# K and V projections split over two row tiles of 64, with the audio turned by plain matmuls

## The edit

The 256 dimensions of audio and of the K and V weights are stored as four groups of 64 instead of two of 128. Row tile 0 (partitions 0 to 63) holds the keys 0 to 832 and row tile 1 the keys 768 to 1600, so that a matmul of K or V contracts over 64 rows, and two matmuls for different keys are issued alternately, one for each row tile, into two side banks. K becomes 4 paired units of 24 matmuls (384 to 418 columns), V 6 paired units of 24 and one single unit of 12 matmuls (256 columns). ScalarE copies two tiles after each pair. The audio is turned by ordinary float32 matmuls with the identity as the moving operand, 64 dimensions at a time, each into the upper or lower half of a bank's partitions: 52 a batch instead of 26 transposes. The side units are spread over the steps anew; the steps 19, 37, 47 and 51 have none. In the set-up, the K and V weights are turned in the same way, VectorE takes the statistics of the second batch between two K units, and eight units of the second batch (`EARLY`) run before the first scores. In the last batch each step is mixed in the next step, not in pairs. The audio's buffer has two tiles instead of three, and the residual is loaded straight into `result`.

The core of the diff:

```diff
-WHOLE = 3
+WHOLE = 2
+LOW_CHUNKS = SC // 2
+GROUPS = D // TILE
+WIDE = P * LOW_CHUNKS + SLAST + SLAST % 2
+K_EDGES = ((0, 384, 768), (0, 418, WIDE))
+KPIECES = 2
+PAIRED = ("K", "V")
+PRODUCTS = [(g, a, b) for g in range(GROUPS) for a, b in ((0, 0), (0, 1), (1, 0))]
...
-    1: "XT0 XT1", 3: "O3- QT0", 5: "XT2 XT3", 7: "A0- XT4", 9: "XT5 QP0", 11: "QP1 ", 13: "XT6 K0",
-    15: "K1", 17: "O0 K2", 19: "K3", 21: "F0-", 23: "F1-",
-    25: "V0 V1", 27: "V2 V3", 29: "O1 V4", 31: "V5 V6", 33: "V7", 35: "V8", 37: "V9",
-    39: "K4", 41: "K5", 43: "O2 K6", 45: "K7", 47: "V10", 49: "V11", 51: "V12",
+    1: "XT0", 3: "O3- QT0", 5: "XT1", 7: "A0- XT2", 9: "XT3 QP0", 11: "XT4 XT5", 13: "K0",
+    15: "XT6", 17: "O0 QP1", 18: "XT7", 20: "K1", 21: "F0-", 23: "V0", 25: "F1-", 27: "V1", 29: "O1",
+    31: "V2", 33: "V3", 35: "V4", 39: "K2", 41: "V5", 43: "O2", 45: "K3", 49: "V6",
...
+EARLY = {"XT0": 39, "QT0": 40, "XT1": 41, "XT2": 43, "XT3": 45, "QP0": 46, "XT4": 48, "XT5": 50}
...
+def side_banks(order, banks):
+
+    places, single, pair = {}, 0, 0
+    for at in order:
+        if UNITS[at][1] in PAIRED:
+            places[at] = (pair, pair + 1)
+            pair = (pair + 2) % banks
+        else:
+            places[at] = (single,)
+            single = (single + 1) % banks
+    return places
...
+LAST_MIXES = {}
+for k in range(STEPS):
+    LAST_MIXES.setdefault((k + (2 if k > 0 and k % SC == 0 else 1)) % STEPS, []).append(k)
+LAST_MIXED_COPY = {SC * (q + 1) % STEPS: q for q in range(QUADS)}
...
+        def k_piece(index, par):
+
+            half, piece = divmod(index, KPIECES)
+            lo, hi = K_EDGES[par][piece], K_EDGES[par][piece + 1]
+            to = P * LOW_CHUNKS * par + lo
+            return half, lo, hi, slice(to, min(to + hi - lo, S))
+
+        def v_chunk(index, par):
+
+            c = index + LOW_CHUNKS * par
+            return c, P if c < SC - 1 else SLAST
+
+        def v_sides(index):
+
+            return (0, 1) if index < LOW_CHUNKS else (1,)
...
+        def xt_columns(index):
+
+            part, g = divmod(index, GROUPS)
+            return g, 4 * P * part, 4 * P if part == 0 else WIDE - WIDE % 2 - 4 * P - SLAST % 2
...
-        def project(out, stationary, moving):
-
-            products = [(i, a, b) for i in range(DC) for a, b in ((0, 0), (0, 1), (1, 0))]
-            for at, (i, a, b) in enumerate(products):
-                mm = nc.tensor.matmul(out, stationary(a, i), moving(b, i),
-                                      start=(at == 0), stop=(at == len(products) - 1))
-            return mm
-
-        def weight_bank(n):
-
-            return (found[:, 1, :], found[:, 2, :], scores[:, 0, :], scores[:, 1, :])[n]
+        def project(outs, stationary, moving):
+
+            for at, (g, a, b) in enumerate(PRODUCTS):
+                for par, out in outs:
+                    mm = nc.tensor.matmul(out, stationary(par, a, g), moving(par, b, g),
+                                          start=(at == 0), stop=(at == len(PRODUCTS) - 1))
+                    if at == len(PRODUCTS) - 1:
+                        yield mm
...
+            def turn(out, of, unity):
+
+                return nc.tensor.matmul(out, of, unity, start=True, stop=True)
...
+                if n < 2:
+                    for g in range(GROUPS):
+                        for o in range(DC):
+                            first = D * (g % 2) + P * o
+                            for par in range(2):
+                                mm = turn(weight_banks(n)[g // 2][half_rows(par), first:first + P],
+                                          w_in[:, n, o, TILE * g:TILE * (g + 1)], ident[:, :])
...
+            def paired(kind, index, n, at):
+
+                banks = side_bank(at, n)
                 if kind == "V":
-                    c, rows = index, P if index < SC - 1 else SLAST
...
+                    outs = [(par, banks[par][0:v_chunk(index, par)[1], 0:D]) for par in v_sides(index)]
+                    ends = project(
+                        outs,
+                        lambda par, a, g: (audio_hi, audio_lo)[a][half_rows(par), g, P * index:P * index + v_chunk(index, par)[1]],
+                        lambda par, b, g: (w_hi, w_lo)[b][half_rows(par), 1, g, :])
...
+                    outs = [(par, banks[par][:, 0:k_piece(index, par)[2] - k_piece(index, par)[1]]) for par in range(2)]
+                    ends = project(
+                        outs,
+                        lambda par, a, g: (w_hi, w_lo)[a][half_rows(par), 0, g, P * half:P * (half + 1)],
+                        lambda par, b, g: (audio_hi, audio_lo)[b][half_rows(par), g, k_piece(index, par)[1]:k_piece(index, par)[2]])
+                for mm in ends:
+                    mm.then_inc(full[kind], 2 // len(outs))
...
+                if kind == "XT":
+                    g, first, width = xt_columns(index)
+                    pe.wait_ge(normed, SC * n + (LOW_CHUNKS + 4 if first == 0 else SC))
+                    dims = slice(TILE * g, TILE * (g + 1))
+                    for j in range(first // P, min(first // P + 4, LOW_CHUNKS)):
+                        for par in range(2):
+                            mm = turn(side[half_rows(par), P * j - first:P * (j + 1) - first],
+                                      audio[:, j + LOW_CHUNKS * par, dims], ident[:, :])
+                    if first > 0:
+                        for par in range(2):
+                            mm = turn(side[half_rows(par), width - SLAST:width],
+                                      audio[0:SLAST, SC - 1, dims], ident[0:SLAST, 0:SLAST])
...
+                    act.wait_ge(full["K"], 2 * (PER["K"] * n + index + 1))
+                    if n == 0 and index == KPIECES:
+                        act.wait_ge(bias_stored, DMA)
+                    if n > 0:
+                        act.wait_ge(k_low, 2 * (PER["K"] * n + index))
+                    for par in range(2):
+                        half, _, _, to = k_piece(index, par)
+                        width = to.stop - to.start
+                        if n == 0:
+                            nc.scalar.activation(parts_of_k(n, half)[:, 0, to], banks[par][:, 0:width], ACT.Copy)\
+                                .then_inc(k_high, 1)
+                        else:
+                            nc.scalar.activation(k_whole[:, par, 0:width], banks[par][:, 0:width], ACT.Copy)\
+                                .then_inc(taken["K"], 1)
...
+                    for par in v_sides(index):
+                        c, rows = v_chunk(index, par)
+                        nc.scalar.activation(v_rows[0:rows, n % 2, c, :, 0:HD],
+                                             banks[par][0:rows, 0:D].rearrange("p (h d) -> p h d", d=HD),
+                                             ACT.Copy, scale=mask_t[0:rows, c, n:n + 1])\
+                            .then_inc(taken["V"], 2 // len(v_sides(index)))
...
+            def second_statistics():
+
+                dve.wait_ge(normed, SC)
+                for c in range(SC):
+                    statistics(1, c)
+                    if c > 0:
+                        aggregate(1, c - 1)
+                aggregate(1, SC - 1)
+                add_eps(1)
```

More of the change, by code:

```diff
@@ L128, with mixes, mixed_copy @@
 MIXED_COPY = {2 * -(-SC * (q + 1) // 2) % STEPS: q for q in range(QUADS)}
+LAST_MIXES = {}
+for k in range(STEPS):
+    LAST_MIXES.setdefault((k + (2 if k > 0 and k % SC == 0 else 1)) % STEPS, []).append(k)
+LAST_MIXED_COPY = {SC * (q + 1) % STEPS: q for q in range(QUADS)}
+def mixes(b, k):
+    if k == 0:
+        return [(b - 1, step) for step in (LAST_MIXES if b == B else MIXES)[k] if 0 <= b - 1 < B]
+    return [(b, step) for step in (LAST_MIXES if b == B - 1 else MIXES).get(k, ()) if 0 <= b < B]
+def mixed_copy(b, k):
+    if k == 0:
+        return (b - 1, QUADS - 1) if 0 <= b - 1 < B else None
+    q = (LAST_MIXED_COPY if b == B - 1 else MIXED_COPY).get(k)
+    return (b, q) if q is not None and 0 <= b < B else None
 SCORE_BANKS, FOUND_BANKS, SIDE_BANKS = 2, 3, 2
+PLACES = side_banks(range(len(UNITS)), SIDE_BANKS)
+FIRST_PLACES = side_banks(FIRST_UNITS, SIDE_BANKS + SCORE_BANKS)
 HALVES = 2 * STEPS
@@ L138, with steps_of, last_side_use @@
 Q_DMAS = 2 * len(Q_ROWS)
-def first_slot(at):
-    return FIRST_UNITS.index(at) % (SIDE_BANKS + SCORE_BANKS)
 def last_first_unit(slot, at=None):
     before = FIRST_UNITS if at is None else FIRST_UNITS[:FIRST_UNITS.index(at)]
-    return [first for first in before if first_slot(first) == slot][-1:]
+    return [first for first in before if slot in FIRST_PLACES[first]][-1:]
+def steps_of(kind):
+    return 2 if kind in PAIRED else 1
+def last_side_use(at, bank, b):
+    for back in range(0, 2):
+        for n in range(at - 1 if back == 0 else len(UNITS) - 1, -1, -1):
+            if bank in PLACES[n] and 0 <= b - back + UNITS[n][3] < B:
+                return n, -back
+    return None
 def last_use(entries, at, banks, b):
@@ L309, in side_units, with bank_of, half_rows @@
```

(127 more changed lines are left out.)

152 lines of the change are left out of this document (72 added, 80 removed).

## What the kernel has to compute

```python
a = _layer_norm(audio_kv, ln_gamma, ln_beta)            # (8, 1601, 256)
Q = (hidden_states @ Wq.T)   ...                        # (8, 256, 256) -> 16 heads of 16
K = (a @ Wk.T)               ...
V = (a @ Wv.T)               ...
scores = einsum('bhtd,bhsd->bhts', Q, K) * HEAD_DIM ** -0.5
scores = where(mask, scores, -inf)
attn = softmax(scores, axis=-1)
out = einsum('bhts,bhsd->bhtd', attn, V)
return hidden_states + tanh(gate) * (out @ Wo.T)
```

## Where the time went without the edit

| | |
|---|---|
| time, median of 3 runs | 845.02 us (843.91 to 849.67) |
| the profiled execution | 845.68 us, span 843.9 us |
| PE busy | 808.9 us, 96% of the span |
| VectorE, ScalarE, GpSimd busy | 637.0 us (75%), 588.8 us (70%), 344.0 us (41%) |
| chain of waits | PE 87%, VectorE 8%, ScalarE 2% |
| the K and V projections (line 360) in that chain | 18% |
| from 300 to 400 us | PE 99.68, VectorE 80.12, ScalarE 75.30 us busy, granted clock 1.00 |
| first scores | at 77.5 us |
| one batch | 95.4 us (the same K unit starts at 340.11 and at 435.49 us) |
| from 760 to 780 us, in the last batch | PE 18.69 us busy, granted clock 0.74 |

### Profiler output for the unedited kernel

How to read it: one execution, slowest core, us unless ns; L and a number is a source line. 1 busy time by engine, 2 the same in 40 slices (tenths; PEclk the granted TensorE clock), 3 DMA queues, 4 the chain that set the end, 5 groups by cost and what they waited for, 6 DMA issues and landing times.

```text
span 843.9 us, 19953 instructions
## 1 busy us (share of the span) xinstructions
PE 808.9 (96%) x7517; PEld 541.5 (64%) x7517; DVE 637.0 (75%) x1571; ACT 588.8 (70%) x1109; POOL 344.0 (41%) x344
## 2 busy tenths in 40 slices
PE   5879999999999999999999999999999999999986
PEld 4856667666666666666666666666666666665543
DVE  6588788777977788777977788777987787786810
ACT  4622867787677867787677867787677867775672
POOL 6438421963058421973058421863058430200000
PEclk9775999999999999999999999999999999997996
DMA  4764566086624577085633667075732647070000
GB/s 144 177 96 60 106 135 113 3 120 152 115 38 61 104 139 123 3 119 151 109 48 47 101 146 133 2 115 143 116 53 42 107 55 132 2 115 9 27 2 13
DMA packets 49887, 73.30 MB, mean 87 GB/s; under 512 B 13160, under 2 KB 43384, under 8 KB 49792
## 3 DMA queue, kind: packets, MB, share of 16 engines
q1 hardware_dynamic: 49104, 72.03, 47.7%
q10 hardware_dynamic: 688, 0.00, 0.0%
HBM read 25.78 MB, written 6.87 MB: 39 GB/s over the span
## 4 chain that ended last, share of the span: by engine, by line
PE 87%; DVE 8%; ACT 2%; issue 1%; DMA 1%; POOL 0%; SPq 0%; ACTq 0%; DVEq 0%
PE found L644 24%; PE mixed L662 23%; PE sides L360 18%; PE scores L623 11%; DVE piece_max L821 5%; PE sides L569 3%; PE sides L588 2%; PE sides L605 2%; PE sides L593 1%; ACT probs L790 1%; DVE bn L901 1%; DMA text<-in_x 1%; PE scores L360 1%; PE sides L600 1%; PE sides L581 1%
## 5 line engine op out<-in xcount | busy, mean ns | idle before, releaser
L821 DVE TENSOR_REDUCE piece_max<-found 128x1 f32<-128x400 f32 (+2 forms) x1024 | 541.1, 566 | 128.9 <-PE found L644 125.2
L790 ACT ACTIVATE probs<-scores 128x512 f32<-128x512 f32 x832 | 452.1, 596 | 180.8 <-PE scores L623 178.3
L644 PE MATMUL found<-k_rows,q_rows 51*128 51x400 f32 (+1 forms) x1024 | 341.4, 403 | 8.3 <-DVE piece_max L821 7.9
L623 PE MATMUL scores<-q_rows,k_rows 51*128 51x256 f32 x1664 | 302.7, 312 | 7.6 <-ACT probs L790 7.6
L644 PEld LDWEIGHTS found<-k_rows,q_rows 51*128 51x128 f32 x1024 | 194.0, 190 | 149.0 <-DVE piece_max L821 100.6
L662 PE MATMUL mixed<-probs,v_rows 128*17 128x256 f32 x3328 | 224.4, 388 | 0.2 <-ACT probs L790 0.2
L623 PEld LDWEIGHTS scores<-q_rows,k_rows 51*128 51x128 f32 x1664 | 207.7, 187 | 18.3 <-ACT probs L790 15.8
L662 PEld LDWEIGHTS mixed<-probs,v_rows 128*17 128x17 f32 x3328 | 76.8, 97 | 78.2 <-issue 20.3
L370 POOL TENSOR_SCALAR audio<-audio,mean_var,rstd 128x256 f32<-128x256 f32 x91 | 110.2, 1221 | 24.2 <-DVE rstd L926 21.7
L1021 POOL TENSOR_TENSOR rstd<-var_eps,minus_half 128x13 f32<-128x13 f32 x8 | 19.6, 2455 | 173.4 <-DVE var_eps L910 173.4
L1042 POOL CAST k_parts<-k_whole 128x400 fp32r<-128x400 f32 (+2 forms) x56 | 29.0, 518 | 89.4 <-ACT k_whole L763 84.2
(11 more groups left out here) (106 smaller groups left out, 665.7 us busy)
## 6 DMA issues: line engine op xcount, KB each, us to landing
k_rows<-k_parts SPq DMA_DIRECT2D x360, 100.1 KB
audio<-in_ctx SPq DMA_DIRECT2D x24, 512.0 KB, 5.9
q_rows<-q_scratch SPq DMA_DIRECT2D x48, 128.0 KB, 4.2
q_scratch<-q_parts SPq DMA_DIRECT2D x8, 512.0 KB, 7.2
k_rows<-v_rows SPq DMA_DIRECT2D x24, 100.1 KB
text<-in_x SPq DMA_DIRECT2D x8, 256.0 KB, 2.7
residual<-in_x SPq DMA_DIRECT2D x8, 256.0 KB, 4.0
out_dram<-result SPq DMA_DIRECT2D x8, 256.0 KB, 2.8
```

The costliest lines, as they stand in the source:

```text
L623: mm = nc.tensor.matmul(scores[:, at % SCORE_BANKS, T * j:T * (j + 1)], k_rows[first:first + ALL_ROWS, 2 * q + j, P * c:P * (c + 1)], q_ro ...
L644: nc.tensor.matmul(found[:, at % FOUND_BANKS, 0:hi - lo], q_rows[first:first + ALL_ROWS, b % 2, pair, P * c:P * (c + 1)], k_rows[first:fir ...
L790: nc.scalar.activation(probs[:, k % PROBS, 2 * T * half:2 * T * (half + 1)], scores[:, at % SCORE_BANKS, :], ACT.Exp)\
L821: nc.vector.tensor_reduce(piece_max[:, q % 2, TC * (2 * (j % 2) + j // 2) + c, piece:piece + 1], found[:, at % FOUND_BANKS, 0:width], AX.X ...
```

## A guess before measuring

TensorE, never idle, was the bound: 6 us a batch saved, less 2.8 for turning and 1 for copies, left 2.2, 17 us in eight; set-up about nothing, last batch about 1 gained: 827 us, range 808 to 848.

## Measured

The edit cost 11.9% of the run time.

The changed kernel takes 949.38 us (median of 4 runs, 944.32 to 953.92) against 845.06 us, 104 us or 12% more by the medians. Over the fast runs the ratio is put at 1.119, with a 95% interval of 1.1146 to 1.1233. The profiled execution took 949.6 us, with a span of 947.8 us. The prediction was 827 us.

What follows compares the result with a forecast made beforehand.

Steps and rivals of the forecast that it cites:

- TensorE's passages: Array switches between whole-height and half-height matmuls: 0.26 to 0.30 us lost, 0.45 us estimated for both in an odd step.
- The time from one of TensorE's stages to the next is what counts: Steady batch: TensorE is never idle at full clock, so the time between its stages sets the kernel's time.
- Half-height pairs run two at a time: K and V units: twice the matmuls, two at once, 2.1 us a K pair, 1.3 us a V pair, streaming unchanged.
- 14 odd steps lose their passages: Of 26 odd steps a batch, 14 no longer switch between matmul heights, 0.45 us each: 6 us a batch saved.
- The turning: Audio turned by plain matmuls, two instructions per transpose and twice as many, two column tiles sharing: about 2.8 us more a batch.
- ScalarE's two copies: After each pair, 0.95 us of copying delays the next exponentials behind two score banks: estimated 1 us more a batch.
- The set-up: Before the batches: slower weight turns offset by moved statistics and eight units done ahead: about nothing.
- The last batch: End of the kernel: claimed to gain about 1 us.
- The strongest way to the other side: Turns not overlapping, 5.5 us more a batch, copies holding every pair 0.3 us: 875 us; slower given chance 0.18.

## Review

### Why the prediction was wrong

It forecast 827 us, 18 us faster, from TensorE's passages; 949.4 us were measured, 104 us slower. **The largest single cause is a wait that the forecast did not look for: SyncE's queue of transfers became part of the path.** Its order is fixed: next audio, next queries, then the row maxima that the third quad's scores need. The change moved the last audio turn from step 13 to step 18 and the last query unit from step 11 to step 17, so the queue starts later, and in the fourth batch it reaches the maxima 5.5 us after they are ready. TensorE stood 3.2 us at step 26 there, and then worked at a granted clock of 0.57 in the next 4 us, where 16 matmuls of a mix took 1.91 us for 1.06. With the queries' transfers left out after the first batch (so that later batches use queries that were not loaded), and nothing else changed, the kernel took 911.0 us, 38 us less; the wait and the half clock were gone. In the seventh batch of the changed kernel, which has the queries' transfers but no audio left to load, the wait is gone too: so it takes both, the late audio load and the queries' store that is queued behind it and lands in 7.4 us instead of 2.9. In the profiled executions 43 us of the 104 lie in the steps behind these waits (39.6 in steps 25 to 27, 3.4 in steps 38 and 39, against the run without the transfers); the medians differ by 38, as the first and last batches of the two executions differ as well.

The account of the two profiled executions, 103.9 us: 43.0 for the queue's waits and the clock behind them; 31.0 in the set-up; 39.7 that are left over the first seven batches, 5.7 a batch, for TensorE's and ScalarE's own work; less 9.8 in the last batch. Point by point:

- *The time from one of TensorE's stages to the next is what counts, since TensorE is never idle.* That holds for the kernel before. As a premise for the kernel after it failed: it takes for granted that everything that feeds TensorE stays on time. Spreading the side units anew was treated as free. It was the change's most expensive part.
- *Half-height pairs run two at a time, 2.1 us for a K pair and 1.3 us for a V pair, and joining the scores' tiling removes the passages.* Right for K (2.11 us); a V pair takes 1.52 us, 0.24 us more than it streams. The Trainium skill, "TensorEngine Tiling (Array Packing)", section "Key Properties", says that changing the tiling mode, not just the tile, drains TensorE; the traces agree, with 1.30 us for a whole-height K unit that streams 1.00 us, and no such excess on the K pair. What costs the V pair its 0.24 us is not shown.
- *14 odd steps lose their passages, 6 us a batch.* This step failed. It counted what TensorE saves in a step as time saved. But an odd step without a unit lasts 1.25 us, one round through a score bank: 0.6 us until the exponential starts, 0.6 us for it, and only then the next score. Bunching whole-height K and V units in the kernel before, with no other change, made it 26 us slower (874.3 us for 848.5), 3.6 us a middle batch. Time that is taken out of one step and put into another is saved only down to this floor. The Trainium skill, "TensorEngine Tiling (Array Packing)", section "PSUM Bottleneck", says that tiling speeds up TensorE but not the emptying of PSUM; here the exponential that reads a score bank is that emptying, and TensorE waited 0.29 us for it in an empty step of the bunched kernel. By difference (5.7 = 3.5 for turns + 3.6 for bunching - the passages) the passages gave back about 1.4 us a batch. That is an estimate, as the bunched run does not place its units exactly as the change does.
- *The turning costs 2.8 us a batch.* Right in kind, and two column tiles do share the array: eight plain turns in 16 instructions take 1.09 us, as eight transposing matmuls did. Half-height units needed twice as many turns, and the term measured 3.5 us (7.25 us of TensorE's time for 3.78).
- *ScalarE's two copies cost 1 us a batch.* Not separated by a run.
- *The set-up: about nothing.* This step failed too: the first scores start at 107.0 us instead of 76.0. With the eight early units put back, they start at 89.6 us and the kernel takes 932.9 us, 16.5 us less. TensorE takes its work in order, so the first early turn, which waited 5.8 us for GpSimd's normalisation, held up the searches behind it; and each early unit of 16 turning instructions took 1.97 us there, at half clock, instead of 1.09, where the sum had the units done ahead as a gain. The other 13.6 us were read from the trace only. The first audio turn starts at 26.1 us for 19.3, behind K and V weights turned in 64 instructions (14.8 to 19.2 us) instead of 8 (13.9 to 15.0 us). The first K unit starts at 35.4 us for 26.1, and from there to the first search pass 30.1 us for 23.1; from the first search to the first scores, without the early units, 24.0 us for 26.8. What each of these pieces would be worth alone was not measured.
- *The last batch gains 1 us.* It gained 9.8 us, 90.9 for 100.7, with a mean granted clock of 0.96 for 0.88. Mixing every step, so that TensorE stands less between mixes, is the likely reason; no run tested it alone, and in the other runs with the change the last batch takes 89.4 to 97.0 us.
- *The strongest way to the other side was put at 875 us, by turns that do not overlap and copies that hold up pairs.* The size of the miss came from neither: the queue was not among the mechanisms weighed, and the early units stood in the sum as a gain.

With the queries' transfers and the early units both left out the kernel took 890.8 us. So even with the two found costs gone the change stays 45 us slower, which is the set-up's chain (13.6) and the 5.7 us a batch, less the last batch.

Left open: whether the maxima could leave in time by another queue or another order. Putting them ahead of the queries in the same queue could delay the K transfers behind it, which the next batch's searches need; this was not tried. Moving XT6, XT7 and QP1 up removed the wait at step 26 too (steps 25 to 27: 5.9 us), but gained only 6 us (943.7 us): steps 13 to 16 grew from 8.3 to 12.4 us, as K0 behind XT6 waited 0.86 us for the second of the two side banks that a paired unit needs, and a search behind the moved units waited 1.11 us for VectorE.

### What to carry to other kernels

Before moving a unit to a later step, look up who waits for its end, the DMA queue above all: SyncE's in-order queue, which was busy or waiting from 467.9 to 512.3 us of one batch here, has a deadline for its first item, and a late start shows up far away, as a wait for data that was ready 5.5 us before it was sent. Work taken out of a step is worth only what lies above the floor that the next engine sets for that step; read that floor from a step that has no other work before adding up savings. Work put early stands in its engine's order, and holds up whatever is behind it if its own input is late.

### What the runs showed of the hardware that was not expected

A stand in the middle of full work cost more than its length. In the fourth batch TensorE stood 3.2 us and had a granted clock of 0.57 in the next 4 us; steps 25 to 27 took 11.1 us there, for 5.9 without the wait. Over the whole run 27.4 us of such waits went with 43 us lost. A 512 KB store landed in 7.4 us behind the audio load and in 2.9 us without it. Half-height pairs of 64 x 128 came close to streaming in K (2.11 us for 2.09 us of columns), with 24 weight loads of 128 columns hidden in them, and less so in V (1.52 us for 1.28).
